# The up-projections of the last six blocks as seven half-width block products

## What was changed

For the last six blocks, the product of (w1, w3) by x is seen as a 2 x 2 block product: rows are w1 and w3, the contraction is cut in two halves of 256, and the 512 tokens in two halves of 256. Seven products of 256-long contraction by 256 tokens replace the eight, in the Strassen (Winograd) form. Each is two tiles of three matmuls with 256 columns, so a hidden piece takes 42 up matmuls of 256 columns. The weight sums are made in the expert stage, on VectorE (sums, low parts) and ScalarE (high parts), half a hidden piece in each of the first 14 groups and two halves in the last, and stored to a DRAM image of eight pieces (`wide_d`). In the last stage two pieces stay in SBUF and the other six are loaded again in every block from ScalarE's queue. The sums of x are made on VectorE (`mix_x`), and seven instead of four tiles of x are split into high and low parts. The products lie in pairs in the four PSUM banks, and VectorE puts U and V together with seven additions of 256 columns (`mix`, `end_gate`); ScalarE copies the first product out of PSUM, applies silu to an SBUF tile, and rounds. The down matmuls are as before, but are issued two token tiles at a time, between the products 5 and 6 and after product 6. The x of the next block is loaded and turned a block ahead.

```diff
+    NP = 7
+    HT = T // 2
+    UP1_A, SUM_2, DIF_3, SUM_1, UP1_B, UP3_B, DIF_4, UP3_A = range(8)
+    MADE_AS = (0, 4, 1, 2, 3, 5, 6, 7)
...
+    wide_d = nc.dram_tensor("wide_d", (HC, P, 2 * 2 * NP * P), F32, kind="Internal").ap()
...
+        XM = [(halves(x1h, 0), halves(x1l, 0), raw(0, 0), 4), (halves(x1h, 1), halves(x1l, 1), xsum[:, 1], 6),
+              (xmh[0][:], xml[0][:], raw(0, 1), 7), (halves(x1h, 2), halves(x1l, 2), xsum[:, 0], 5),
+              (halves(x1h, 3), halves(x1l, 3), raw(1, 0), 4), (xmh[1][:], xml[1][:], xdif[:], 8),
+              (xmh[2][:], xml[2][:], raw(1, 1), 4)]
+        MADE, MIXES = 8, 7
...
+        def groups_and_sums(eng, body):
+            last = value(eng, LAST, 0, GROUPS_MAX - 1, SURE - 1)
+            with eng.Fori(0, WITH // 2) as i:
+                for k in range(2):
+                    body(i * 2 + k, i * 2 + (k + 1), ((i, k),))
+            with eng.Fori(WITH, last) as g:
+                body(g, g + 1, ())
+            body(last, None, ((HC - 1, 0), (HC - 1, 1)))
             return last
...
+            for j in range(2 * HC):
+                pool.wait_ge(wide_lo, j + 1)
+                pool.wait_ge(wide_out, WIDE_0 + 16 * j)
+                alone(pool)
+                pool.dma_start(image(j)[:, j % 2], wide[1][:, j % 2].rearrange("p a i c -> p (a i c)").bitcast(F32)
+                               ).then_inc(wide_out, 16)
+                if j == 2:
+                    load_home(0)
+                if j + 2 < 2 * HC:
+                    pool.wait_ge(raw_in, RAW_0 + 64 * (j + 2))
+                    load_parts(j + 2)
+            pool.wait_ge(wide_out, WIDE_0 + 32 * HC)
+            load_home(1)
...
+            def load_wide(h):
+                alone(act)
+                act.dma_start(wide[home_of(h)][:].rearrange("p k a i c -> p (k a i c)").bitcast(F32), wide_d[MADE_AS.index(h)]
+                              ).then_inc(wide_in[home_of(h) - 2], 16)
+            def cut_wide(i, k):
+                act.wait_ge(summed, i * 8 + (4 * k + 4))
+                act.wait_ge(wide_out, i * 32 + (16 * k - 16 + WIDE_0))
+                nc.scalar.copy(wide[1][:, k, 0], parts[:, k, 0:NP]).then_inc(wide_hi, 1)
...
+            def split_gate(b, h):
+                act.wait_ge(F.g_f, b * HC + (h + 1))
+                if h >= 2:
+                    act.wait_ge(F.o_ps, b * (HC - 1) + (h - 1))
+                elif not first(b):
+                    act.wait_ge(*((F.o_ps, b * (HC - 1)) if h == 0 else (F.sum_ps, b * TT)))
+                nc.scalar.copy(gTh[:, h % 2], slf[:, h % 2]).then_inc(F.g_hi, 1)
...
+            def fblock(b, ends):
+                for h in range(HC):
+                    none = first(b) and h == 0
+                    was = (b, h - 1) if h > 0 else (b - 1, HC - 1)
+                    if not none:
+                        end_gate(*was)
+                        if was[1] in (1, 2, 3):
+                            load_wide(was[1] + 4)
+                        if was[1] in (5, 6, 7) and not (ends and h > 0):
+                            load_wide(was[1] - 4)
+                    act.wait_ge(prod_ps, b * (NP * HC) + (NP * h + 2))
+                    nc.scalar.copy(m1s[:], place(0)).then_inc(m1_sb, 1)
+                    if not none:
+                        split_gate(*was)
+                    if h == 0 and not first(b):
+                        cut_x1(b, NP - 1)
+                    if h == HC - 1 and not ends:
+                        for i in range(NP - 1):
+                            cut_x1(b + 1, i)
+            fblock(0, False)
+            with act.Fori(1, NF - 1) as b:
+                fblock(b, False)
...
+            def sum_weights(i, k):
+                dve.wait_ge(raw_in, i * 128 + (64 * k + 64 + RAW_0))
+                for n, (to, a, b, op) in enumerate(((SUM_1, UP3_A, UP3_B, ALU.add), (SUM_2, SUM_1, UP1_A, ALU.subtract),
+                                                    (DIF_3, UP1_A, UP3_A, ALU.subtract),
+                                                    (DIF_4, UP1_B, SUM_2, ALU.subtract))):
+                    if n in (1, 3):
+                        dve.wait_ge(summed, i * 8 + (4 * k + (n + 1) // 2))
+                    tt(parts[:, k, to], parts[:, k, a], parts[:, k, b], op).then_inc(summed, 1)
...
+            def cut_wide(i, k):
+                dve.wait_ge(wide_hi, i * 2 + (k + 1))
+                tt(wide[1][:, k, 1], parts[:, k, 0:NP], wide[1][:, k, 0].bitcast(F32), ALU.subtract).then_inc(wide_lo, 1)
...
+            def mix_x(b, i):
+                dve.wait_ge(xq_turned, b * MADE + (TT + i))
+                to, a, c = ((xsum[:, 0], raw(0, 1), raw(0, 0)), (xsum[:, 1], raw(1, 1), xsum[:, 0]),
+                            (raw(0, 1), raw(1, 1), raw(0, 1)), (xdif[:], raw(1, 0), xsum[:, 1]))[i]
+                tt(to, a, c, ALU.subtract).then_inc(xq_turned, 1)
+            def cut_x1(b, i):
+                hi, lo, of, _ = XM[i]
+                dve.wait_ge(xf_hi, b * NP + (i + 1))
+                tt(lo, of, hi.bitcast(F32), ALU.subtract).then_inc(xf_lo, 1)
+            def mix(b, h, i, to, other):
+                dve.wait_ge(prod_ps, b * (NP * HC) + (NP * h + min(i // 2 * 2 + 2, NP)))
+                tt(to, place(i), other, ALU.add).then_inc(mixed, 1)
+            def end_gate(b, h):
+                dve.wait_ge(mixed, b * (MIXES * HC) + (SUMS + MIXES * h + 4))
+                mix(b, h, 6, slf[:, h % 2, HT:T], slf[:, h % 2, HT:T])
+            def by_silu(b, h):
+                dve.wait_ge(F.silu, b * HC + (h + 1))
+                tt(slf[:, h % 2], vv[:, h % 2], slf[:, h % 2], ALU.mult).then_inc(F.g_f, 1)
...
+            def fblock(b, work):
+                for h in range(HC):
+                    none = first(b) and h == 0
+                    was = (b, h - 1) if h > 0 else (b - 1, HC - 1)
+                    s1, s2 = slf[:, h % 2, 0:HT], slf[:, h % 2, HT:T]
+                    v1, v2 = vv[:, h % 2, 0:HT], vv[:, h % 2, HT:T]
+                    todo = work.get(h, {})
+                    if not none:
+                        end_gate(*was)
+                    todo.get("first", lambda: None)()
+                    if not none:
+                        by_silu(*was)
+                    todo.get("second", lambda: None)()
+                    if not none:
+                        split_gate(*was)
+                    dve.wait_ge(m1_sb, b * HC + (h + 1 + CUTS))
+                    mix(b, h, 1, s2, m1s[:])
+                    dve.wait_ge(mixed, b * (MIXES * HC) + (SUMS + MIXES * h + 1))
+                    mix(b, h, 2, v1, s2)
+                    dve.wait_ge(mixed, b * (MIXES * HC) + (SUMS + MIXES * h + 2))
+                    mix(b, h, 3, v2, v1)
+                    mix(b, h, 3, s2, s2)
+                    todo.get("third", lambda: None)()
+                    mix(b, h, 4, s1, m1s[:])
+                    dve.wait_ge(mixed, b * (MIXES * HC) + (SUMS + MIXES * h + 3))
+                    mix(b, h, 5, v1, v1)
+                    todo.get("last", lambda: None)()
+            def split_gate(b, h):
+                dve.wait_ge(F.g_hi, b * HC + (h + 1))
+                tt(gTl[:, h % 2], slf[:, h % 2], gTh[:, h % 2].bitcast(F32), ALU.subtract).then_inc(F.g_lo, 1)
...
+            def head(b):
+                return {0: {"first": all_of((cut_x1, b, 4)), "second": all_of((cut_x1, b, 5)), "third": all_of((cut_x1, b, 6)),
+                            "last": all_of((prepare, b + (F0 - 1), b + 1), (start_sum, b + 1, (0, 1)))},
+                        1: {"second": all_of((start_sum, b + 1, (2,))), "third": all_of((start_sum, b + 1, (3,)))}}
             with dve.Fori(1, NF - 1) as b:
-                ffn_dve(dve, F, b, {2: lambda: end_sum(b + 1), 4: lambda: turn_block(b + 1)})
-                cut_block(b + 1)
-                start_sum(b + F0, b + 2)
-            ffn_dve(dve, F, NF - 1, {2: lambda: end_sum(NF), HC - 3: lambda: whole_sum(NF - 1 + F0, NF + 1, acc)})
+                ends = [(end_sum, b + 1, n) for n in range(2 * TT)]
+                fblock(b, {**head(b),
+                           **{h: {"third": all_of((turn_tile, b + 1, h - 2)), "last": all_of(*ends[2 * h - 4:2 * h - 2])}
+                              for h in range(2, 6)},
+                           6: {"third": all_of((mix_x, b + 1, 0), (mix_x, b + 1, 1)),
+                               "last": all_of((mix_x, b + 1, 2), (mix_x, b + 1, 3))},
...
-            def banks_f(h, i):
-                t = G.index((U, V)[i][h])
-                pe.wait_ge(y_sb, last * TT + (t + 1 + Y_FREE))
-
-            def fblock(b):
-                ffn(F, b, x1h, x1l, banks_f if first(b) else None, lambda k: pe.wait_ge(xf_lo, b * KC + k + 1),
-                    lambda t: pe.wait_ge(acc, t + 1 if first(b) else acc_before(b + 1) + (t + 1)))
-            fblock(0)
-            with pe.Fori(1, NF) as b:
-                fblock(b)
...
+            def free(b, h, bank):
+                if first(b) and h == 0:
```

(185 more changed lines are left out.)

63 lines of the change are left out of this document (54 added, 9 removed).

## The computation

```python
# stage 0: x = x + (x + x @ (base + low-rank part made from the condition))
# stage 1, on the result:
D, HS, HE, E, K = (512, 1024, 512, 8, 2)
xf = x.reshape(-1, C)
shared = jax.nn.silu(xf @ w1) * (xf @ w3) @ w2          # w1, w3: 512 x 1024; w2: 1024 x 512
s = jax.nn.sigmoid(concatenate([xf, tf], -1) @ router_W)
_, topk_idx = jax.lax.top_k(s + router_bias, K)
...                                                     # gates, normalised over the two
h = jax.nn.gelu(einsum('nc,ech->enh', xf, W1e), approximate=False)
y = jnp.einsum('enh,ehc->enc', h, W2e)
routed = jnp.einsum('ne,enc->nc', combine, y)
return x + (shared + routed) / 3
```

## The kernel as it stood

| | |
|---|---|
| time, median of 3 runs | 1060.43 us (1059.9 to 1060.79) |
| the profiled execution's own time | 1059.05 us |
| its span | 1057.3 us |
| TensorE matmul busy | 1046.0 us (99%) |
| TensorE weight load busy | 854.4 us (81%) |
| VectorE busy | 500.6 us (47%) |
| ScalarE busy | 380.2 us (36%) |
| GpSimd busy | 143.3 us (14%) |
| chain that ended last | TensorE 96%, VectorE 2%, DMA 1%, issue 1% |
| granted TensorE clock | full speed in every slice |
| DMA | 186.20 MB, mean 176 GB/s |

### Its profile

The page is one execution under the profiler, slowest core; times in us unless marked ns, Lnnn a source line. Parts: engine busy times, 40 slices in busy tenths (PEclk is TensorE's granted clock), DMA queues, the critical chain, the costliest instruction groups (busy, mean ns, idle before and its releaser), DMA issues.

```text
span 1057.3 us, 15124 instructions
## 1 busy us (share of the span) xinstructions
PE 1046.0 (99%) x5098; PEld 854.4 (81%) x5098; DVE 500.6 (47%) x1054; ACT 380.2 (36%) x655; POOL 143.3 (14%) x171
## 2 busy tenths in 40 slices
PE   8999999999999999999999999999999999999998
PEld 6677778888888888888888888788888888888887
DVE  4117546455246664566555663454434244342335
ACT  3113334331236656666566664212121121211211
POOL 2030566510000000000000000322200202002020
PEclk9999999999999999999999999999999999999999
DMA  9955796998236868886676654638303333033131
GB/s 324 394 210 173 253 351 250 299 274 233 72 73 198 247 200 241 267 244 199 177 204 214 199 159 119 199 120 239 116 4 80 119 79 119 0 83 115 40 119 40
DMA packets 149416, 186.20 MB, mean 176 GB/s; under 512 B 9262, under 2 KB 93230, under 8 KB 149350
## 3 DMA queue, kind: packets, MB, share of 16 engines
q1 hardware_dynamic: 138598, 151.13, 47.3%
q0 software_dynamic: 10784, 34.61, 9.9%
HBM read 118.09 MB, written 67.63 MB: 176 GB/s over the span
## 4 chain that ended last, share of the span: by engine, by line
PE 96%; DVE 2%; DMA 1%; issue 1%; SPq 0%; ACT 0%; ACTq 0%; DVEq 0%
PE K L1573 11%; PE K L1575 11%; PE K L1574 11%; PE M L1573 5%; PE M L1574 5%; PE Rb L1575 5%; PE Rb L1573 5%; PE L L1573 5%; PE L L1575 5%; PE L L1574 5%; PE Rb L1574 5%; PE M L1575 5%; PE Rb L1689 3%; PE M L1615 2%; PE M L1619 2%; PE M L1617 2%
## 5 line engine op out<-in xcount | busy, mean ns | idle before, releaser
L505 ACT ACTIVATE slf<-K 128x512 f32<-128x512 f32 x64 | 38.2, 597 | 203.3 <-PE K L1575 203.2
L510 ACT CAST gTh<-slf 128x512 fp32r<-128x512 f32 x64 | 39.8, 621 | 180.5 <-DVE slf L520 178.9
L1573 PE MATMUL M<-w2h,gTh 128*128 128x512 f32 x256 | 99.8, 390 | 0.5 <-DVE gTl L524 0.5
L1575 PE MATMUL M<-w2h,gTl 128*128 128x512 f32 x256 | 99.6, 389 | 0.0
L1574 PE MATMUL M<-w2l,gTh 128*128 128x512 f32 x256 | 99.6, 389 | 0.0
L844 POOL DMA_INDIRECT yb<-ys_d,pos_fix x64 | 61.9, 967 | 271.6 <-DVE total L1492 253.6
L1573 PE MATMUL K<-x1h,w13h 128*128 128x512 f32 x224 | 87.3, 390 | 1.5 <-ACT yo L999 1.5
L1575 PE MATMUL K<-x1h,w13l 128*128 128x512 f32 x224 | 87.1, 389 | 0.0
L1574 PE MATMUL K<-x1l,w13h 128*128 128x512 f32 x224 | 87.1, 389 | 0.0
L520 DVE TENSOR_TENSOR slf<-L,slf 128x512 f32<-128x512 f32 x32 | 22.1, 690 | 131.6 <-PE L L1575 127.2
L1419 DVE TENSOR_TENSOR e2l<-e2raw,e2h 128x512 fp32r<-128x512 f32 x64 | 41.3, 687 | 79.9 <-ACT e2h L978 79.9
(11 more groups left out here) (298 smaller groups left out, 2472.8 us busy)
## 6 DMA issues: line engine op xcount, KB each, us to landing
w2c<-in_L_cond_w_dram SPq DMA_DIRECT2D x8, 2048.0 KB, 10.9
e1raw<-in_L_cond_W1e_dram SPq DMA_DIRECT2D x16, 1024.0 KB, 7.1
e2raw<-in_L_cond_W2e_dram SPq DMA_DIRECT2D x16, 1024.0 KB, 5.6
xr<-xs_d SPq DMA_DIRECT2D x64, 256.0 KB, 4.6
ys_d<-yo SPq DMA_DIRECT2D x32, 512.0 KB, 7.3
x_d<-x1tok SPq DMA_DIRECT2D x9, 1024.0 KB, 6.2
xs_d<-zeros SPq DMA_DIRECT2D x8, 1024.0 KB, 8.3
xres<-x_d SPq DMA_DIRECT2D x8, 1024.0 KB, 5.9
```

The lines of the kernel that those rows point to most:

```text
L505: nc.scalar.activation(slf[:, h % 2], U[h % 2][:], ACT.Silu).then_inc(ffn.silu, 1)
L510: nc.scalar.copy(gTh[:, h % 2], slf[:, h % 2]).then_inc(ffn.g_hi, 1)
L1573: mm(o, ah, bh_, start=start, stop=False)
L1575: return mm(o, al, bh_, start=False, stop=stop)
```

## A guess before measuring

TensorE's own time was taken as the bound where the change acts. 1060.4 - 18.4 (shorter matmuls) + 4 (stalls) + 2 (stage start) + 2 (last gate) = 1050 us; predicted 1049 us, range 1036 to 1067.

## Measured

New time over old: 1.0301, so slower.

The changed kernel takes 1092.14 us (median of 8 runs, 1088.12 to 1094.94) against 1060.05 us before: 1.0301 times as long, 95% interval 1.0286 to 1.0317. It is 32 us slower, where 11 us faster had been forecast. The profiled execution took 1093.5 us, its span is 1091.8 us.

The account below looks back on a forecast made before the run.

Parts of the forecast that it names:

- the weight sums fit into the expert stage, where VectorE and DMA have room: Expert stage: making and storing the weight sums was taken to fit in spare VectorE and DMA time; no cost was added.
- 2 us for the start of the last stage: Start of the last stage: cutting seven x tiles one by one instead of four costs 2 us.
- 4 us of stalls in all: Last six blocks: VectorE's results may run some 2 us late before TensorE stops; 4 us of stalls counted in all.
- 4 + 2 + 2: Costs added in us: 4 for stalls, 2 for the last stage's start, 2 for the last gate.
- 2 us more for the gate: End of the last block: the last gate, behind only half the down matmuls, costs 2 us more.
- TensorE's own arithmetic: Last six blocks: 256-column matmuls take 120 ns, a hidden piece 7.76 us; 3.1 us less a block, -18.4 us for six.
- VectorE nearly keeps up: Last six blocks: VectorE becomes nearly full, about 7.7 us a hidden piece against 7.76 for TensorE; a 256-column addition some 0.4.
- VectorE at 8.3 us a piece: Last six blocks: VectorE's waits and additions set the pace, above 8.15 before, giving 1072 us; slower had chance 0.17.

## Review

### Why the prediction was wrong

**The main cause.** The transfers that the change adds for the wide weights, the sums of w1 and w3 with their high and low parts, are 89 MB (186 to 275). They made other loads and stores late in front of engines that work in order, and TensorE with them. With the sums and products kept, but the wide weights hardly transferred, the kernel took 1067.7 us instead of 1092.1: 24.4 us. In the expert stage, +14.3 us, leaving out the transfers alone gave back 12.4 us, and leaving out the sums' arithmetic alone 1.3. At the handover and in the first block the transfers cost another 6.3 and 10.4 us (28.9 to 22.6 us, 82.5 to 72.1).

**The second cause.** Without those transfers the kernel is still 7.7 us slower than before, and 18.7 above the forecast of 1049 us. The middle four blocks give their gain (8.9 us), but the first takes 9.5 us more than before and the last 2.8. In the trace TensorE waits there for VectorE; no run gave VectorE less work there, so whether its amount or its order is to blame stays open. Another 6.8 us stand in the expert stage, 4.2 of them in a group in which that kernel loads two pieces of wide weights, which the changed kernel does not do there.

**Step that failed: "the weight sums fit into the expert stage, where VectorE and DMA have room".** They had room on average (VectorE 58%, DMA 0.71 before), and the average says nothing of the load of an expert's first weights (e1raw), which was used 8.2 us after its issue and took 7.1. After the change it landed at 9.7 us and was also issued some 1.8 us later in its group (0.3 to 0.5 us behind the group's first matmul instead of 1.4 ahead), so that it was wanted 6.4 us after its issue. It held ScalarE for 47 us in all, and behind it the gelu that TensorE waited for. The forecast gave this stage nothing. That the order was the lever is shown by the kernel with all transfers, in which only the gelus and their low parts were put ahead of the late load: 1081.5 us, 12.1 us off the stage, with the load still landing after 9.7 us. The Trainium skill, in "DMA: Bandwidth & Descriptors", section "Issuing engines are not separate DMA queues", says that transfers issued by different engines run on the same 16 DMA engines and interleave; the trace agrees, as loads and stores from GpSimd's queue slowed SyncE's e1raw from 7.1 to 9.7 us, and landing went back to 7.3 us when most of them were cut to 8 columns.

**Step that failed: 2 us for the start of the last stage.** The forecast counted seven cuts instead of four. It did not ask what else is in flight there: two loads of wide weights beside x, which arrived 13.8 us after its issue instead of 7.1; with those two loads moved elsewhere it was 7.1 again. TensorE idled for 7 us. The last copies of y stood behind the cuts of the late x on ScalarE, so y was stored and gathered late too, which stopped VectorE for 8 us and TensorE for 4.

**Step mis-sized: "4 us of stalls in all".** From the last group on TensorE waited 24.5 us in all, and the forecast had 4 + 2 + 2. It also counted idle time once. After idles of 7.0, 3.9 and 2.9 us, and even of 2.0 us, the granted clock was 0.50 to 0.52 for 3 to 7 us, in which products stand 0.21 us apart instead of 0.12. And VectorE has more to do in the first block than in a steady one (busy for 57 us against 49): even without wide transfers it takes 72.1 us, 9.5 more than before the change, where some 3 less had been forecast. The last gate costs 2.9 us of idle time and then down matmuls at half clock, 0.43 us apart instead of 0.23; the last block takes 4.0 us longer than before, where 2 us more for the gate and 3 us less for the products had been forecast.

**Step that held: TensorE's own arithmetic.** Products of 256 columns stand 0.120 us apart in the trace, as forecast, and a hidden piece takes 7.80 us (7.76 forecast, 8.16 before). Of the 3.1 us per block, 2.45 arrive in the middle four blocks: each down matmul takes 231 instead of 226 ns beside the products, and three of these four blocks wait 0.3 us for the seventh x tile. But only four blocks of six reach that state, for 9.8 us in place of 18.4.

**Step that held in the steady state: VectorE nearly keeps up** (78% busy, an addition 0.41 to 0.43 us), and there the reloads at a DMA share of 0.75 cost nothing, as they are issued three pieces, some 23 us, ahead of their use. The forecast's own terms for a piece add up to 7.6 to 8.1 us, of which it took 7.7, just below TensorE's 7.76; VectorE's busy time was 6.1 us a piece.

**The rival named, VectorE at 8.3 us a piece, is not what happened**: pieces take 7.80 us. The time fell on the slow side chiefly for another reason, one which the forecast had set to zero.

### What to carry to other kernels

Before traffic is added to a stage with a free DMA share, list its transfers with the time from issue to first use beside the time to landing; the one with the least to spare (here 1.1 us) sets what the stage can bear, not the average. If a load may be late, put ahead of its first user, in every queue that works in order, the work that the bottleneck engine waits for; here that order alone was worth 10.7 us of the whole time. Look as well at what else stands behind such a load in an engine's order: here the last copies of y behind the cuts of x. A gain per steady block has to be weighed against the blocks at both ends, and each longer idle of TensorE counted with the half-clock stretch behind it.

### What the runs showed of the hardware that was not expected

- A matmul of 512 columns stands 226 ns from the next among its like, and 231 ns (1.39 us for six) where it alternates with products of 256 columns; the products themselves take 0.120 us.
- The granted clock is at half (0.50 to 0.52) after idles of 7.0, 3.9, 2.9 and 2.0 us. After the first, the spacing of products was 0.21 us for 6.5 us; after the one of 2.0 us the granted clock was 0.52 for 3.4 us.
- SyncE's own issue of four loads of x took 2.0 to 3.7 us before the change and 4.6 to 16.9 us after it, with the wide weights in flight; one issue alone took up to 12.6 us (1.6 before).
